# Attention weights from transposes and float products on TensorE, conversions and ELU's high part on GpSimd

### What is the reference?

```python
def _gat_heads(x, adj, W, a):
    Wh = einsum('bnf,hfo->bhno', x, W)
    f1 = einsum('bhno,ho->bhn', Wh, a[:, :O])
    f2 = einsum('bhno,ho->bhn', Wh, a[:, O:])
    e = f1[:, :, :, None] + f2[:, :, None, :]
    e = where(e > 0, e, 0.01 * e)
    e = where(adj > 0, e, -1e9)
    return einsum('bhnm,bhmo->bhno', softmax(e), Wh)

h = relu(layernorm(x))
h = elu(_gat_heads(h, adj, W_heads, a_heads))        # 4 heads, joined
out = elu(_gat_heads(h, adj, W_out, a_out))
y = relu(out @ w1 + b1) @ w2 + b2 + out
x = x + layernorm(y) * ln_gamma + ln_beta
h = relu(layernorm(x))
x = x + deg * (h @ Wi.T + b) + adj @ (h @ Wj.T)
```

### Which lines change?

`Wa` now comes from TensorE: it transposes the attention vectors and each head's weights (`attention_columns`, `turn_weights`), ScalarE and VectorE copy them out of PSUM (two heads each), and float32 matmuls multiply them (`weights_times_attention`). 19 dummy matmuls (`wake`) stand ahead. GpSimd takes over the adjacency's conversion from int to float, three of the four high parts of the head weights, the shift and half of the first sample's normalisation, the normalisation of the second, and ELU's high part for seven heads. The edge sums are gone: `some` and the first unit's clipped maximum `ge` come from the first unit's row maximum, whose mask step scales by 1 and whose leaky step scales by `some`. Calls are reordered on all engines.

```diff
 TensorE
-            def spread_attention_vectors(h):
-                ...
+            def attention_columns():
+                pe.wait_ge(ids_made, 2)
+                pe.wait_ge(ld_avec, 16)
+                to = bank("acol", 0, acol_made, 1)
+                for k in range(KC):
+                    last = tp(to[:, cols(k, 2 * H)], avec_f[:, cols(k)], ident[0:2 * H, 0:2 * H])
+                last.then_inc(acol_psum, 1)
+            def wake(count):
+                pe.wait_ge(ids_round, 1)
+                for _ in range(count):
+                    mm(psum("wt", H - 1)[:, 0:P], ident_r[:, :], ident_r[:, :], start=True, stop=True, skip_group_check=True)
+            def turn_weights(h):
+                ...
+                for ot in range(KC):
+                    for k in range(KC):
+                        last = tp(to[:, ot * O + k * P:ot * O + (k + 1) * P], heads_w[:, k, h, cols(ot)], ident[:, :])
+                last.then_inc(wt_psum, 1)
+            def weights_times_attention(h):
+                ...
+                for k in range(KC):
+                    at = 2 * H * (KC + k) + 2 * h
+                    for ot in range(KC):
+                        last = mm(to[:, at:at + 2], turned[h][:, ot * O + k * P:ot * O + (k + 1) * P], acol[:, ot, 2 * h:2 * h + 2],
+                                  start=h == 0 and k == 0 and ot == 0, stop=ot == KC - 1, skip_group_check=True)
+                last.then_inc(wa_psum, 1)
-            spread_attention_vectors(0)
-            spread_attention_vectors(1)
-            spread_attention_vectors(2)
-            spread_attention_vectors(3)
+            attention_columns()
+            wake(10)
+            wake(9)
+            turn_weights(0)
+            turn_weights(1)
             make_hT(0)
-            project(0, 0, 0)
+            weights_times_attention(0)
+            turn_weights(2)
+            turn_weights(3)
+            weights_times_attention(1)
+            weights_times_attention(2)
+            weights_times_attention(3)
             feature_rows(0)
             transpose_adjacency(0)
             transpose_adjacency(1)
-            transpose_adjacency(2)
             spread(0)
             feature_columns(0)
+            transpose_adjacency(2)
+            transpose_adjacency(3)
             spread(1)
+            project(0, 0, 0)
             project(0, 0, 1)
-            transpose_adjacency(3)
             project(0, 1, 0)
             project(0, 1, 1)
             transposes(0, 0)
+            spread(2)
             transposes(0, 1)
             attention(0, 0)
-            spread(2)
             make_hT(1)
 ScalarE
-                    act.wait_ge(edges_made, 2)
...
-                    nc.scalar.activation(p[:, t, :], q[:, t, :], ACT.Prelu, bias=f1[:, t:t + 1], alpha=SLOPE)\
+                    nc.scalar.activation(p[:, t, :], q[:, t, :], ACT.Prelu, bias=f1[:, t:t + 1], alpha=SLOPE,
+                                         scale=1.0 if n else some[:, t:t + 1])\
...
-            weights_hi(0)
-            normalise_nodes(0)
-            weights_hi(1)
-            weights_hi(2)
+            normalise_nodes(0, (0, 1))
+            weights_hi(0)
+            turned_weights(0)
+            attention_columns()
+            turned_weights(1)
             split_hT(0, 0)
             split_hT(0, 1)
-            edge_sums(0)
-            edge_sums(1)
-            weights_hi(3)
-            values_hi(0, 0, 0)
-            adjacency_float(0)
-            adjacency_float(1)
             feature_rows(0)
...
-            elu_hi(0, 0)
-            elu_hi(0, 1)
...
 VectorE
+                tiles = cols(half, 2)
+                dve.wait_ge(unit_masked, 2 * half + 2)
+                stt(ge[:, tiles], g[:, tiles], EDGELESS, g[:, tiles], ALU.is_gt, ALU.mult).then_inc(edge_max, 1)
+                ts(some[:, tiles], g[:, tiles], EDGELESS, None, ALU.is_gt).then_inc(some_made, 1)
+            def turned_weights(h):
+                dve.wait_ge(wt_psum, h + 1)
+                nc.vector.tensor_copy(turned[h], psum("wt", h)[:, :]).then_inc(wt_made[h], 1)
...
-            split_avec()
             node_statistics(0)
-            weigh(0)
-            node_shifts(0)
-            weigh(1)
-            weigh(2)
             lo_hT(0, 0)
             lo_hT(0, 1)
-            weigh(3)
-            split_wa()
+            turned_weights(2)
+            turned_weights(3)
             make_mask(0)
             make_mask(1)
-            rows_with_edges(0)
-            rows_with_edges(1)
-            values_lo(0, 0, 0)
+            split_wa()
             node_statistics(1)
             feature_lo(0)
             adjacency_lo(0)
+            adjacency_lo(1)
             masked(0, 0)
+            rows_with_edges(0)
+            masked(0, 1)
             maximum(0, 0)
...
 GpSimd
+            def adjacency_float(half):
+                pool.wait_ge(mask_made, half + 1)
+                words = adj_w[half].rearrange("p t n -> p (t n)")
+                nc.gpsimd.tensor_copy(words, words.bitcast(I32)).then_inc(adj_float, 1)
+            def elu_hi(n, k):
+                ...
+                ts(hi, part, 1.0, 1.0, ALU.mult, ALU.mult).then_inc(elu_hi_made, 1)
...
-            deviation(0, 0)
-            zero_featrow()
+            node_scales(0)
+            normalise_nodes(0, (2, 3))
             weights_lo(0)
+            weights_hi(1)
             weights_lo(1)
+            adjacency_float(0)
+            adjacency_float(1)
+            weights_hi(2)
+            weights_hi(3)
             weights_lo(2)
             weights_lo(3)
...
             elu_less(0, 0)
             elu_less(0, 1)
-            add_beta(0)
+            elu_hi(0, 0)
+            elu_hi(0, 1)
             elu_lo(0, 0)
             elu_lo(0, 1)
```

More of the change, by code:

```diff
@@ L30 @@
 MASKED = -float(2 ** 100)
+EDGELESS = -float(2 ** 99)
+POOL_HEADS = (1, 2, 3)
 OUT = "out"
@@ L50, in bank_of @@
     if step == "adjT":
-        return (4, 5, 1, 0)[n]
+        return OT[n % 2]
     if step in ("tr_last", "tr_out"):
@@ L59, in bank_of @@
         return LATE_BANKS[step][n]
-    return {"featrow": 3, "featcol": 0, "row": 3, "feat": 0, "deg": 1}.get(step, GA[n % 2])
+    if step == "wt":
+        return (OT + AC)[n]
+    return {"featrow": 3, "featcol": 0, "row": 3, "acol": 3, "wa": 3, "deg": 1}.get(step, GA[n % 2])
 def gnn_kernel(nc, x, adj, W_heads, a_heads, W_out, a_out, w1, b1, w2, b2, ln_gamma, ln_beta, W_msg, b_msg, out):
@@ L94, in gnn_kernel @@
         deg = sb("deg", [P, NT])
-        edges = sb("edges", [P, NT])
+        ge = sb("ge", [P, NT])
         some = sb("some", [P, NT])
@@ L103, in gnn_kernel @@
         pick = sb("pick", [P, 1 + 2 * H], F32R)
-        avec = sb("avec", [P, O], F32R)
+        acol = sb("acol", [P, KC, 2 * H])
+        ones_r = sb("ones_r", [P, 2], F32R)
+        ones_f = sb("ones_f", [P, 2])
         xa = sb("xa", [P, NT, F])
@@ L110, in gnn_kernel @@
         f1col = sb("f1col", [P, NB, NT, H])
-        wa_f = sb("wa_f", [P, KC, 2 * H])
-        ones_r = sb("ones_r", [P, 2], F32R)
-        ones_f = sb("ones_f", [P, 2])
+        negmean = sb("negmean", [P, NT])
         q = sb("q", [P, NT, N])
@@ L151, in gnn_kernel @@
         step = sem("step")
-        avec_made = sem("avec_made")
-        avec_psum, wa_made, wa_set = sem("avec_psum"), sem("wa_made"), sem("wa_set")
+        acol_psum, acol_made = sem("acol_psum"), sem("acol_made")
+        wt_psum, wt_made = sem("wt_psum"), [sem(f"wt_made{h}") for h in range(H)]
+        wa_psum, wa_hi_made, wa_set = sem("wa_psum"), sem("wa_hi"), sem("wa_set")
         adj_float, mask_made = sem("adj_float"), sem("mask_made")
         deg_psum, deg_made = sem("deg_psum"), sem("deg_made")
-        edges_made, some_made = sem("edges_made"), sem("some_made")
+        edge_max, some_made = sem("edge_max"), sem("some_made")
         adj_psum, adj_hi, adj_lo = sem("adj_psum"), sem("adj_hi"), sem("adj_lo")
         msgw_psum, msgw_hi, msgw_lo = sem("msgw_psum"), sem("msgw_hi"), sem("msgw_lo")
-        wp_hi, wp_lo = sem("wp_hi"), sem("wp_lo")
+        wp_hi, wp_lo = [sem(f"wp_hi{h}") for h in range(H)], sem("wp_lo")
         late_hi, late_lo = sem("late_hi"), sem("late_lo")
@@ L179, in gnn_kernel @@
         ln_sh = [sem(f"ln_sh{k}") for k in range(3)]
+        nodes_neg = sem("nodes_neg")
         first_nodes = [sem(f"first_nodes{k}") for k in range(2)]
         nodes_loaded, nodes_normalised = sem("nodes_loaded"), [sem(f"nodes_normalised{b}") for b in range(NB)]
+        late_nodes_normalised = sem("late_nodes_normalised")
         hT_psum, hT_hi, hT_lo = sem("hT_psum"), sem("hT_hi"), sem("hT_lo")
@@ L224, in gnn_kernel @@
         pick_f = flat(q)[:, O:O + 1 + 2 * H]
-        wa = wa_f[:, :, :]
-        products = [flat(t).rearrange("p (s o) -> p s o", o=O) for t in pT]
+        turned = q[:, 1, :], q[:, 2, :], q[:, 3, :], yb[:, 0, :]
         xs = xa, xb
@@ new lines, in wake @@
+            def wake(count):
[3 more added lines that the diff above has]
```

(203 more changed lines are left out.)

### Where does the old version spend its time?

The page is one execution under the profiler, slowest core; times in us unless marked ns, Lnnn a source line. Parts: engine busy times, 40 slices in busy tenths (PEclk is TensorE's granted clock), DMA queues, the critical chain, the costliest instruction groups (busy, mean ns, idle before and its releaser), DMA issues.

```text
span 207.6 us, 3720 instructions; the slowest of 8 cores (205.6 to 207.6 us)
## 1 busy us (share of the span) xinstructions
PE 188.0 (91%) x1260; PEld 169.8 (82%) x1260; DVE 152.0 (73%) x400; ACT 138.1 (67%) x287; POOL 89.0 (43%) x129
## 2 busy tenths in 40 slices
PE   1259856999999999999999999999999999999993
PEld 1235844879899899998989989899999997999793
DVE  4789999478977936678879576658675976887443
ACT  3199795938998986899959958561798157314300
POOL 5542507944632635679355562420662532122000
PEclk9999996699999999999999999999979999999999
DMA  5989720030000000000000000300000000000023
GB/s 135 244 236 285 113 103 5 0 101 2 3 0 0 2 3 2 0 3 0 0 0 3 0 0 5 103 0 3 0 0 3 0 0 0 3 0 2 3 91 113
DMA packets 7515, 8.12 MB, mean 39 GB/s; under 512 B 700, under 2 KB 6600, under 8 KB 7496
## 3 DMA queue, kind: packets, MB, share of 16 engines
q1 hardware_dynamic: 7496, 7.88, 14.0%
HBM read 6.83 MB, written 1.05 MB: 38 GB/s over the span
## 4 chain that ended last, share of the span: by engine, by line
PE 80%; DVE 10%; ACT 4%; DMA 3%; issue 1%; SPq 1%; DVEq 0%; ACTq 0%
PE bank L335 22%; PE bank L337 21%; PE bank L336 21%; PE bank L414 8%; DMA p<-L_gnn_W_heads 3%; DVE q L1134 2%; PE bank L559 2%; PE bank L513 2%; DVE mask L1320 1%; ACT xa L704 1%; PE bank L523 1%; PE bank L388 1%; PE bank L423 1%; DVE p L1166 1%; PE bank L394 1%
## 5 line engine op out<-in xcount | busy, mean ns | idle before, releaser
L1134 DVE CUSTOM_DVE_ANT_0 q<-mask,bank,some 128x512 f32<-128x512 bf16 x40 | 27.8, 742 | 6.7 <-PE bank L394 4.1
L1170 DVE TENSOR_TENSOR pT_lo<-bank,pT_hi 128x512 fp32r<-128x512 f32 x40 | 26.0, 682 | 7.3 <-ACT pT_hi L695 7.1
L764 ACT ACTIVATE p<-p,nm 128x512 f32<-128x512 f32 x40 | 28.5, 723 | 0.3 <-DVE nm L1153 0.3
L695 ACT ACTIVATE pT_hi<-bank 128x512 fp32r<-128x512 f32 x40 | 22.2, 599 | 8.8 <-PE bank L414 8.1
L1552 POOL TENSOR_SCALAR yb<-yb 128x512 f32<-128x512 f32 x20 | 12.3, 625 | 35.5 <-ACT yb L786 35.5
L335 PE MATMUL bank<-pT_hi,Wh_hi 128*128 128x512 f32 x64 | 26.4, 413 | 0.0
L1557 POOL TENSOR_TENSOR h_lo<-yb,h_hi 128x512 fp32r<-128x512 f32 x14 | 17.9, 1294 | 19.0 <-ACT h_hi L695 19.0
L337 PE MATMUL bank<-pT_hi,Wh_lo 128*128 128x512 f32 x64 | 25.5, 398 | 0.0
L336 PE MATMUL bank<-pT_lo,Wh_hi 128*128 128x512 f32 x64 | 25.5, 398 | 0.0
L414 PE MATMUL bank<-ident,p 128*128 128x128 f32 x144 | 20.7, 287 | 3.2 <-DVE p L1166 2.5
L742 ACT ACTIVATE p<-q,f1col 128x512 f32<-128x512 f32 x32 | 21.0, 718 | 2.1 <-DVE g L1134 2.1
(11 more groups left out here) (205 smaller groups left out, 580.9 us busy)
## 6 DMA issues: line engine op xcount, KB each, us to landing
p<-L_gnn_W_heads SPq DMA_DIRECT2D x4, 256.0 KB, 6.5
p<-adj SPq DMA_DIRECT2D x2, 512.0 KB, 10.4
xb<-x SPq DMA_DIRECT2D x2, 512.0 KB, 8.6
p<-L_gnn_W_out SPq DMA_DIRECT2D x1, 1024.0 KB, 16.6
xa<-x SPq DMA_DIRECT2D x2, 256.0 KB, 3.8
y<-L_gnn_w SPq DMA_DIRECT2D x2, 256.0 KB, 12.4
xa<-L_gnn_W SPq DMA_DIRECT2D x1, 512.0 KB, 9.7
p<-x SPq DMA_DIRECT2D x1, 512.0 KB, 3.9
```

The lines of the kernel that those rows point to most:

```text
L695: return nc.scalar.activation(out_ap, in_ap, ACT.Copy)
L764: nc.scalar.activation(p[:, t, :], p[:, t, :], ACT.Exp, bias=nm[:, n % 2, t:t + 1], accum_out=rsum[:, t:t + 1]).then_inc(unit_exp, 1)
L1134: nc.vector.tensor_tensor_reduce(out=q[:, t, :], in0=mask[:, t, :], in1=psum("row", n)[:, :], scale=some[:, t:t + 1], scalar=-3e38, op0=AL ...
L1170: tt(pT[1][:, jt, :], psum(tr_step(n), jt)[:, :], f32(pT[0][:, jt, :]), ALU.subtract).then_inc(probs_lo, 1)
```

### How fast was the old version?

| what | value |
|---|---|
| median of 3 runs | 209.21 us (209.18 to 209.28) |
| the profiled execution's own time | 209.36 us |
| its span, slowest core | 207.6 us (all cores 205.6 to 207.6) |
| TensorE busy | 188.0 us, 91% |
| VectorE busy | 152.0 us, 73% |
| ScalarE busy | 138.1 us, 67% |
| GpSimd busy | 89.0 us, 43% |
| chain that ended last | TensorE 80%, VectorE 10%, ScalarE 4%, DMA 3% |

### What did the forecast say?

TensorE was taken to bound 40 to 180 us, so the gain was sought at the start, with GpSimd its new limit: 209.2 - 3.5 (earlier first attention) - 0.5 (clock) = 205.2 us, range 202.2 to 207.8 us.

### Faster or slower?

The edit cost 3.7% of the run time.

The changed kernel takes 216.57 us (median of 4 runs, 215.86 to 218.49) against 209.19 us: slower by a ratio of 1.0369 (95% interval 1.0339 to 1.0400).

What follows compares the result with a forecast made beforehand.

Steps and rivals of the forecast that it cites:

- the new limit of the start is GpSimd: At the start, GpSimd's two conversions, two weight copies and two subtractions end about 6.3 us after they start; first leaky step waits.
- the first leaky step, forecast near 23 us: At the start, waits for GpSimd's conversions, copies and subtractions; starts near 23 us if the mask starts near 14 us.
- VectorE was to gain about 4 us: At the start, 16 products of 5.5 us together go, two PSUM copies of about 0.65 us each come.
- the mask to start near 14 us: On VectorE at the start, the mask, behind the weighing at 16.85 us before, starts near 14 us.
- the gain of 3.5 us: At the start, the first attention begins near 33.3 us instead of 36.78 us, 3.5 us earlier.
- The dummy matmuls gave no protection: Before the first attention, they come too early to keep TensorE's clock up; some half-speed stretch is expected again.
- The 0.5 us counted for a shorter half-speed stretch: TensorE's half-speed stretch, 35 to 40 us before, comes again, perhaps shorter, for another 0.5 us gained.
- the steady stage would neither gain nor lose: GpSimd takes ELU copies, 1.24 us a head, where it has room; ScalarE loses as much; nothing is counted.
- never idle: From 40 to 180 us TensorE is always busy and sets the length; the change takes no matrix work out.
- the strongest way to the other side: Output projections of seven heads each wait 0.65 us for GpSimd's queue: 4.6 us back, 209.8 us; chance of slower overall 0.08.

### Why was the prediction wrong?

The prediction was 205.2 us (202.2 to 207.8), faster with a chance of 0.88; measured were 216.57 us.

**The main cause.** Computing the attention weights on TensorE instead of VectorE costs the whole loss: with the weighing (the 16 multiplications with sums) put back on VectorE and all the rest of the change left in, the kernel took 209.29 us, 1.0003 times the time before (0.9981 to 1.0026). On TensorE the 16 transposes (4.1 us) and 32 short product instructions (7.0 us) fill, with the node transposes, 7.2 to 20.2 us on core 5, the slowest, so `Wa` is rounded at 20.2 us where it had been at 16.6, and VectorE, freed of its multiplications, idles 3.02 us for it. Ten of the 16 product calls taken out gave 213.07 us, so these ten carry about 3.5 of the 7.3 us; how the rest divides among the transposes, their copies and the other six calls stays open.

**What the failed step was.** The prediction said that the new limit of the start is GpSimd, and priced its conversions and copies at 6.3 us. That size was right (16.66 to 22.7 us, 6.1 us), but it was not the limit; TensorE was. The work added to TensorE got no term in the sum at all: the prediction looked only at matrix work in the steady stage, where indeed nothing was added. So the first leaky step, forecast near 23 us, began at 28.16 us on core 5 and 25.48 us on core 4.

Two smaller steps failed with it. VectorE was to gain about 4 us and the mask to start near 14 us; it started at 15.91 us on core 5, only 0.9 us earlier than before, since most of the freed time became waiting: 5.23 us for ScalarE's rounding of the transposed nodes and 0.84 us for TensorE's transposes of the weights. And the gain of 3.5 us does not follow from the steps given for it: the first leaky step began at 24.01 us before, so one near 23 us wins 1.0 us, and no row stands for the other 2.5. With the weighing back on VectorE the leaky step did begin at 22.66 to 23.55 us, and the first attention came 1.4 us earlier on average, at 33.35 to 35.04 us.

**The clock.** The prediction knew that TensorE ran at half speed in 35 to 40 us, and used that only for the first attention. The level counts in the first 20 us as well: 16 products took 3.41 us on the four cores at 1.2 GHz and 1.84 to 1.93 us on the four that had 2.4 GHz between about 12 and 16 us. On these four the first attention began at 36.14 to 37.48 us, 0.9 us later on average than on the same cores before, and their mean span went from 206.8 to 207.0 us; on the four low ones it went from 206.6 to 211.9 us. So in the profiled execution nearly all of the lost time lies on the cores at the low level, though at the high level the change gained nothing either. No run held the level fixed, so what the clock alone costs stays open. The dummy matmuls gave no protection, as forecast: without them the kernel took 217.03 us. The 0.5 us counted for a shorter half-speed stretch at the first attention came on some cores (its matmuls follow each other every 0.23 us on core 4) and not on core 5, where the first ones took 0.43 us each.

**The second loss.** The late `Wa` moves VectorE's scaling of the first rows onto GpSimd's splitting of another weight: a pair of tiles that took 0.87 us took 1.89 and 2.04 us on core 5, and up to 2.26 us on core 3. It also takes an early GpSimd: on core 1, where `Wa` was late too but that splitting began only at 35.44 us, the pairs took 1.19 and 1.35 us. The page "SBUF — State Buffer" of the Trainium skill, section "Who interferes with whom", says that VectorE in its two-port modes, which a `tensor_scalar` can enter, and GpSimd exclude each other for a whole instruction. The trace agrees so far: with GpSimd held back the pairs took 0.87 and 0.88 us on the slowest core, and the kernel 213.87 us, 2.7 us less. The prediction didn't have this. It is a consequence of the late `Wa`: with the weighing back on VectorE that splitting began at 32.56 us or later, after the scaling had ended on every core, and holding GpSimd back as well moved the time by no more than 0.3 us (209.01 against 209.29 us).

**What held.** That the steady stage would neither gain nor lose: from the first attention to the end the cores took 170.9 us on average, 171.1 before, with ELU's high part on GpSimd. (The "never idle" that the prediction said of TensorE from 40 to 180 us was 0.3 us off, before and after.) So the strongest way to the other side that was named, output projections waiting for GpSimd, didn't happen either; the slower end came by another way. And the rest of the change, even alone, was not worth the 3.5 us forecast: with the weighing back on VectorE the mean span of the cores fell from 206.7 to 205.4 us, but the time, which goes by the slowest core, didn't move. The longest spans there belong to cores 0, 2 and 7 (205.9 to 207.0 us), whose first attention matmul still took 0.78 us; on the others (203.5 to 205.8 us) it took 0.47 to 0.49.

### What carries over to other kernels?

Work taken off a full engine has to be priced on the engine that receives it, at the stage where it runs and at the clock that this engine has there, and it has to be asked whether the receiver's result stands on the chain; here a TensorE with room to spare took some 11 us, at its low clock level, where VectorE's 16 multiplications had taken 5.5. A later start of one step also moves the steps behind it onto other engines' work: look at what will run beside them. And where the slowest of several cores counts, read the rows of all cores: one core's clock in the first microseconds is not the other's.

### What did the runs show of the hardware?

- A float32 product with only two columns is dearer than a 128x128 transpose. One call is two instructions in the trace, and each is nearly as long as a transpose: 0.21 us at the low clock (3.41 us for 16) and 0.115 to 0.12 us at the high one (1.84 to 1.93 us), a transpose in the same stretch 0.24 and 0.13 us (1.95 and 1.07 us for eight).
- In one execution the cores ran the same first matmuls at different levels of the clock: eight products took 1.05 us on core 4 and 1.73 us on core 5, with the granted clock of core 5 shown as 1.00 in that stretch. Core 4 fell back to 0.50 at 15.7 us, with TensorE busy throughout, and its next eight products took 1.83 us.
- GpSimd loses too when it meets VectorE: its subtraction took 1.55 instead of 1.30 us, its rounding 0.79 instead of 0.62.
